# Attention stage: scores made two units ahead of the sums, with four slots of masked scores

## What was changed

TensorE makes the scores of units 0 and 1 before the first sum, and then, at unit u, those of unit u + 2 instead of u + 1. `sm` has four slots, so that a unit's slot is overwritten one unit later. The five banks of `ring` stay, and so do all counts and orders on the other engines.

```diff
-        RING, SLOTS, MOST_ROWS = 5, 3, 512 // S
+        RING, SLOTS, AHEAD_BY, MOST_ROWS = 5, 4, 2, 512 // S
...
-                scores(b, 0, 0)
-                scores(b, 0, 1)
+                for u in range(AHEAD_BY):
+                    for e in range(2):
+                        scores(b, u, e)
                 for u in range(NU):
-                    if u + 1 < NU:
-                        scores(b, u + 1, 0)
+                    if u + AHEAD_BY < NU:
+                        scores(b, u + AHEAD_BY, 0)
                     gather(b, u, 0)
-                    if u + 1 < NU:
-                        scores(b, u + 1, 1)
+                    if u + AHEAD_BY < NU:
+                        scores(b, u + AHEAD_BY, 1)
                     gather(b, u, 1)
                     if u:
                         gather(b, u - 1, MASKED)
```

## The computation

```python
def _L1_conv_ref(x, Wq, Wk, Wv, Wout, bout):     # x: 8 images of 256 x 28 x 28
    ...
    q = jax.nn.sigmoid(q)                        # 8 heads of 32
    k = jax.nn.sigmoid(k)
    v = v / jnp.maximum(jnp.linalg.norm(v, axis=1, keepdims=True), 1e-12)
    Ik = _integral(k)
    Ikv = _integral(jnp.einsum('bfhw,bghw->bfghw', k, v))
    for w in WINDOWS:                            # (1, 2, 4): window 28, 14, 7
        ws = Hh // w
        wk = _box(Ik, ws, Hh, Ww)                # sum of k over the window
        wkv = _box(Ikv, ws, Hh, Ww)              # sum of k v over the window
        attn = jnp.einsum('bdhw,bdfhw->bfhw', q, wkv)
        norm = jnp.einsum('bdhw,bdhw->bhw', q, wk)
        outs.append((attn / (norm[:, None] + 1e-06)).reshape(b, C, Hh, Ww))
    o = jnp.concatenate(outs, axis=1)
    return jnp.einsum('bchw,oc->bohw', o, Wout) + bout[None, :, None, None]
```

## Where the time went without the edit

| what | value |
|---|---|
| time, median of 3 | 5509.09 us (5499.39 to 5510.25) |
| profiled execution | 5505.07 us, span 5503.3 us |
| attention stage | about 4000 to 5503 us of the span |
| TensorE busy, whole span | 4759.3 us (86%) |
| VectorE, ScalarE busy | 2585.3 us (47%), 2239.5 us (41%) |
| sums, L1873: idle TensorE before them, of it put down to VectorE L1668 | 114.0 us, 108.3 us |
| scores, L1841: idle TensorE before them, of it put down to VectorE L1668 | 75.8 us, 29.2 us |
| 200 us of attention (4200 to 4400 us): TensorE, VectorE, ScalarE busy | 167.51, 120.17, 115.06 us |
| granted TensorE clock, 4513 to 4522 us | 0.52 |
| granted TensorE clock, 4522 to 4560 us | 0.91 |

### Profiler output for the unedited kernel

The page is one execution under the profiler, slowest core; times in us unless marked ns, Lnnn a source line. Parts: engine busy times, 40 slices in busy tenths (PEclk is TensorE's granted clock), DMA queues, the critical chain, the costliest instruction groups (busy, mean ns, idle before and its releaser), DMA issues. The chain is left out here.

```text
span 5503.3 us, 93634 instructions
## 1 busy us (share of the span) xinstructions
PE 4759.3 (86%) x35128; PEld 2945.0 (54%) x35128; DVE 2585.3 (47%) x3939; ACT 2239.5 (41%) x3905; POOL 621.3 (11%) x756
## 2 busy tenths in 40 slices
PE   4599898999998947799999999999958888888887
PEld 2254454545544524566666666666634555555554
DVE  5623523434235156534434444344346665666555
ACT  4522422323234146433333333233335655565554
POOL 0000000000000000000000000000024433344344
PEclk9799999999999978899999999999978988898999
DMA  4211311212122043312212113112033133322331
GB/s 158 88 40 60 99 40 60 79 46 74 41 72 86 14 159 116 93 41 79 79 54 79 57 52 95 55 57 89 17 91 80 35 84 84 79 61 62 82 76 43
DMA packets 121787, 392.89 MB, mean 71 GB/s; under 512 B 32494, under 2 KB 51422, under 8 KB 117140
## 3 DMA queue, kind: packets, MB, share of 16 engines
q1 hardware_dynamic: 121332, 386.43, 23.9%
HBM read 300.32 MB, written 66.18 MB: 67 GB/s over the span
## 5 line engine op out<-in xcount | busy, mean ns | idle before, releaser
L140 PE MATMUL m_ps_y<-weights,m_hh 128*112 128x512 f16 (+1 forms) x6720 | 1363.7, 360 | 36.2 <-issue 22.2
L140 PE MATMUL l_ps_h<-l_xo,weights 128*128 128x448 f16 (+1 forms) x6912 | 1161.4, 331 | 48.0 <-DVE l_xo L884 48.0
L140 PEld LDWEIGHTS m_ps_y<-weights,m_hh 128*112 128x112 f16 x6720 | 844.7, 131 | 478.1 <-issue 50.4
L140 PEld LDWEIGHTS l_ps_h<-l_xo,weights 128*128 128x128 f16 x6912 | 678.6, 98 | 532.3 <-issue 70.7
L1668 DVE SCALAR_TENSOR_TENSOR a_sm<-a_ring,a_sm 112x392 f16<-112x392 f32 (+9 forms) x1408 | 649.7, 496 | 411.4 <-ACT a_sm L1767 399.6
L1767 ACT ACTIVATE a_sm<-a_ring 112x392 f16<-112x392 f32 (+9 forms) x1408 | 577.2, 450 | 454.4 <-PE a_ring L1853 269.1
L1873 PE MATMUL a_acc<-a_sm,a_v 112*64 112x392 f16 (+7 forms) x6720 | 576.8, 296 | 114.0 <-DVE a_sm L1668 108.3
L1561 POOL TENSOR_TENSOR a_sm<-a_sm,a_mask 112x392 f16<-112x392 f16 (+4 forms) x640 | 505.4, 797 | 727.8 <-DVE a_sm L1668 649.9
L140 PE MATMUL l_ps_x<-l_gh,l_xt 112*128 112x504 f16 x1824 | 436.0, 402 | 144.3 <-DVE l_xo L884 88.5
L1275 DVE TENSOR_TENSOR m_y<-m_ps_y,m_y 112x512 f16<-112x512 f32 x280 | 178.3, 637 | 795.0 <-ACT m_y L1231 795.0
L1231 ACT ACTIVATE m_y<-m_ps_y 112x512 f16<-112x512 f32 x280 | 154.5, 552 | 908.7 <-PE m_ps_y L140 908.7
(11 more groups left out here) (178 smaller groups left out, 4058.8 us busy)
## 6 DMA issues: line engine op xcount, KB each, us to landing
l_cm<-pos_d SPq DMA_DIRECT2D x56, 882.0 KB, 6.3
m_cm<-pos_d SPq DMA_DIRECT2D x56, 882.0 KB, 5.7
a_stacks<-q_d SPq DMA_DIRECT2D x144, 196.0 KB, 7.3
h_d<-l_h SPq DMA_DIRECT2D x56, 448.0 KB, 3.6
o_h<-h_d SPq DMA_DIRECT2D x56, 448.0 KB, 3.6
m_h<-h_d SPq DMA_DIRECT2D x56, 448.0 KB, 3.4
l_row<-pos_d SPq DMA_DIRECT2D x56, 441.0 KB, 7.4
m_row<-pos_d SPq DMA_DIRECT2D x56, 441.0 KB, 7.2
```

The source lines that it names most:

```text
L140: mm = pe.matmul(out, lhs(a), rhs(b), start=start and i == 0, stop=stop and i == 2, skip_group_check=True)
```

## On the chip

The edit cost 2.3% of the run time.

The changed kernel took 5633.97 us (median of 4 runs, 5621.32 to 5647.74), the kernel before 5506.53 us (4 runs, 5499.39 to 5510.25). The ratio is 1.0234, with a 95% interval of 1.0206 to 1.0261: about 127 us slower. The profiled execution took 5637.52 us, span 5635.8 us.

What follows compares the result with a forecast made beforehand. TensorE was taken to bound attention, with short waits for VectorE. 36 us more at group starts less 25 us hidden gave 11 us; with about 1 us at each unit 28 and image start, some 16 us slower: 5525 us, range 5465 to 5610.

Steps and rivals of the forecast that it cites:

- 25 us of waits: Before the narrow sums that end a group: the part of 108.3 us that scores two units ahead surely hide.
- those at the starts of groups would grow by 36 us: At 56 group starts: TensorE's stops of 2.35 us in place of some 1.7, 0.65 us more at each.
- ScalarE would stop for the last old sum before copying: At a group's start: the last old sum stands behind the next unit's scores, so ScalarE, done with a high half, waits.
- the scores two units ahead would then stop twice: At a group's start, five banks holding five chunks: two stops of 1.35 and 0.9 us and a small one, 2.35 us.
- the narrow sums at a group's end: Sums that end a group in attention: 25 us of waits for VectorE before them, to be hidden by the change.
- The sum: Over attention: 36 us more at group starts less 25 us hidden before narrow sums, 11 us slower.
- some 16 us with the starts of images and unit 28: The 11 us plus about 1 us at each unit 28 and image start: some 16 us slower in all.
- a risk on the slow side: At a group's start: two stops close together may lower TensorE's clock, as after the stop of 3.04 us; not sized.
- one stop of 3.04 us: At unit 28, seven times, from ScalarE and VectorE: expected to stay; 0.52 of the clock was granted for 9 us after.
- the strongest way to a faster time: Before group starts: four chunks of lead keep VectorE fed, halving waits (42 us), ending near 5445 us; faster by over 0.2%: 0.28.

## Review

### Why the prediction was wrong

**The main cause.** The change cost 127 us because TensorE ran longer at half clock in attention: the granted clock there fell from 0.89 to 0.80, and TensorE was busy 135.6 us longer with the same matmuls, while its idle time stayed the same (280.7 us before, 277.6 us after). With useless matmuls put into the two stops at each group's start, so that a group's first new sum came hardly sooner after the last old one (4.05 us against 4.20 us, the mean of 56 starts) but TensorE was busy for part of that time, the clock was 0.91 and the time 5483.4 us instead of 5634.0 us.

**What held.** The forecast said that the change removes no work, that 25 us of waits would go and that those at the starts of groups would grow by 36 us. In all, 137.5 us of waits for VectorE before sums and scores became 135.0 us, all of it before scores: the 25 us went, and 112.3 us at the starts became 135.1 us, 23 us more. It said that ScalarE would stop for the last old sum before copying, and that the scores two units ahead would then stop twice, for 1.35 and 0.9 us; the start read in the trace shows 1.32 and 0.78 us. The cause it named is shown by the run in which only ScalarE's copies were moved in its order: one stop of 0.40 us was left at such a start, and the time was 5404.9 us, 229 us less. It said that the narrow sums at a group's end would no longer wait, and none does.

**The step that failed.** The sum, 36 us of longer stops less 25 us of waits hidden, valued a stop at its own length. Its result was 11 us, and some 16 us with the starts of images and unit 28 (where the next image is normalised). That last addition doesn't come out: about 1 us at each of 7 and 8 such places is some 15 us, not 5, and would have given some 26 us. Either is near enough for idle time, which changed by 3 us the other way, and neither explains 127 us. The sum left the clock out: it put the clock's cost at nothing. The forecast did name it, as a risk on the slow side: two stops close together might lower the clock, as one stop of 3.04 us had been seen to do, with 0.52 granted for 9 us. It belonged in the sum. At the start read, TensorE was idle for 2.10 of 2.87 us, and the 10 us behind it ran at 0.51; six sums of 392 columns took 1.19 us instead of 0.69 us. A clock under 0.75 followed 47 of the 56 starts, where it had followed 12. Over the stage that made about 634 us at half clock instead of 320 us, and 135.6 us more of TensorE's busy time.

**What could have been read before.** The trace of the kernel before held both cases. A start with stops of 1.15 and 0.44 us, 2.2 us apart, kept the full clock. Another, with stops of 0.79 and 0.93 us, at which TensorE was busy for only 1.29 us of 3, was followed by 8 us at 0.57. Each kind came many times: 37 starts like the first all kept 1.00, and six of seven like the second fell. The forecast drew up two stops close together for every group and still priced them at their length.

**The other parts.** The fourth slot alone took 5507.3 us, no change (ratio 1.0006, 0.9987 to 1.0024). And the strongest way to a faster time, that the longer lead would keep VectorE fed ahead of a group's start, didn't come about: ScalarE stood for 1.37 us before the copy. With the copies moved, TensorE's idle time in the stage did fall, from 280.7 us before the change to 195.4 us.

### What to carry to other kernels

When one engine is sent further ahead, look through the in-order programs of the others for work that waits on what now comes later; here ScalarE's copies, of 0.5 us each, had to move with the change, and moving them turned a loss of 2.3% into a gain of 1.9%. Price a stop of TensorE not by its length alone but by the granted clock in the 10 us behind it, and look for that in the trace at hand, at places where stops already stand close together. If idle time is the same and busy time has grown for the same instructions, as here, look at the granted clock first.

### What the runs showed of the hardware

Stops of 1.32 and 0.78 us with 0.77 us of work between them were followed by a granted clock of 0.51 for 10 us, after 1.00 up to them, though neither alone is as long as the stop of 3.04 us that had been seen to do it. It isn't certain at each start: of 17 with these stops 11 were followed by a clock under 0.75 and five stayed at 1.00. With the stops cut to 0.49 and 0.32 us by work that nobody uses, all 27 such starts stayed at 1.00, and the added work made the whole kernel 22 us faster than the one before, although it executes 1400 matmuls more.
